# An embedding look-up and pairwise-interaction tower: order of mixed copies, place of the wide look-up, halved MLP products

## The edit

SyncE issues the mixed copies of the first two pairs of block 0 between the weight pieces, no longer behind all of them. The rounds of groups 2 and 3 change places, the turn of group 3 goes ahead of the rounds (in later blocks to the end of the block before), and the last six units of look-up (0, 2) go into round 0, in the shared bank. The wide look-up is done in blocks 0 and 2 instead of 0 and 3, so group 5 of block 3 is gathered and that of block 2 isn't; one-hot chunks, bites and MLP stages get new places in each block. In the last block the products of the MLP of block 2 are done in two halves of 256 columns, in rounds of their own. The centred values are copied to SBUF by ScalarE in all but the last norm, and the shared bank is free once the root is taken.

```diff
--- before.py
+++ after.py
@@ -34,7 +34,7 @@
 WIDE_GROUP = 5
 WIDE_TABLE_ROWS = 1250
 WIDE_CHUNKS = 10
-WIDE_BLOCKS = (0, 3)
+WIDE_BLOCKS = (0, 2)
 HOT_P = HOT_TABLE_ROWS // CHUNKS
 PARTS = 3
 SMALL = HOT + WIDE
@@ -68,7 +68,7 @@
     return [((a, x), (a, b), (a, x), (a, b)), ((b, y), (b, y), (b, b), (a, a))]
 
 
-ROUNDS = (cross(2) + paired(0) + cross(3) + paired(1) + cross(4) + cross(5) + paired(2) + cross(6) + cross(7) + paired(3) +
+ROUNDS = (cross(3) + paired(0) + cross(2) + paired(1) + cross(4) + cross(5) + paired(2) + cross(6) + cross(7) + paired(3) +
           cross(8) + cross(9) + paired(4))
 NR = len(ROUNDS)
 FIRST_ROUND = {g: min(i for i, units in enumerate(ROUNDS) for u in units if g in u)
@@ -99,86 +98,107 @@
     return HOT_GROUPS if k == WIDE_GROUP else k
 
 
+ACT_MADE = {(0, WIDE_GROUP): (0, 2, 4, 6, 8), (1, 0): range(7), (1, 1): range(7), (1, 2): range(7),
+            (2, 0): range(5), (2, 1): range(6), (2, 2): range(6), (2, WIDE_GROUP): (0, 1, 2, 3, 4),
+            (3, 0): range(5), (3, 1): (0, 1, 2, 4), (3, 2): range(6)}
+
+
 def act_made(b, k):
-    if k == WIDE_GROUP:
-        return (0, 1, 2, 3, 4, 6, 8) if b else (0, 2, 3, 5, 7, 9)
-    return () if b == 0 else tuple(range(7 if b == 1 else 5 if k == 0 else 6))
-
-
-def spread_out(ahead, k, first, sizes):
+    return ACT_MADE.get((b, k), ())
+
+
+def spread_out(b, k, first, sizes):
     at, places = 0, {}
     for i, size in enumerate(sizes):
-        places[first + i] = (ahead, k, at, at + size)
+        places[first + i] = (b, k, at, at + size)
         at += size
     assert at == PARTS * chunks(k)
     return places
 
 
...
-BITES_FIRST = {**spread_out(0, WIDE_GROUP, 3, (3, 3, 4, 4, 4, 4, 4, 4)),
-               **spread_out(1, 0, 12, (2, 2, 2, 2, 3, 2, 2, 2, 2, 3, 2)),
-               **spread_out(1, 1, 24, (2, 2, 2, 2, 3, 2, 2, 2, 2, 3, 2)),
-               **spread_out(1, 2, 36, (2, 2, 2, 2, 3, 2, 2, 2, 2, 3, 2))}
-BITES_LATER = {**spread_out(1, 0, 0, (2, 3, 3, 2, 3, 3, 2, 3, 3)),
-               **spread_out(1, 1, 30, (2, 3, 3, 2, 3, 3, 2, 3, 3)),
-               **spread_out(1, 2, 39, (2, 3, 3, 2, 3, 3, 2, 3, 3))}
-BITES_LAST = spread_out(0, WIDE_GROUP, 0, (3,) * 10)
...
-EQUALS_FIRST = (at_rounds(0, WIDE_GROUP, (3, 4, 6, 7), (1, 4, 6, 8)) + at_rounds(1, 0, (15,), (7,)) +
-                at_rounds(1, 1, (27,), (7,)) + at_rounds(1, 2, (39,), (7,)))
-EQUALS_LATER = (at_rounds(1, 0, (0, 2, 4), (5, 6, 7)) + at_rounds(1, 1, (21, 23), (6, 7)) +
-                at_rounds(1, 2, (40, 42), (6, 7)) + at_rounds(0, WIDE_GROUP, (1, 4, 6), (5, 7, 9)))
-TURNS_FIRST = {2: 3, 5: 4, 14: 6, 21: 7, 29: 8, 37: 9}
-TURNS_LATER = {1: 3, 5: 4, 9: 5, 16: 6, 22: 7, 30: 8, 38: 9}
-WIDE_LOW_AFTER = 1
-MLP_LATER = {10: "center", 11: "variance", 14: "normalize", 16: "up_0", 17: "up_1", 18: "up_2", 19: "up_3",
-             20: "middle_0_0", 21: "middle_0_1", 22: "middle_0_2", 23: "middle_0_3",
-             24: "middle_1_0", 25: "middle_1_1", 26: "middle_1_2", 27: "middle_1_3", 29: "out"}
-MLP_LAST = {12: "center", 13: "variance", 16: "normalize", 18: "up_0", 20: "up_1", 22: "up_2", 24: "up_3",
-            26: "middle_0_0", 28: "middle_0_1", 30: "middle_0_2", 32: "middle_0_3",
-            34: "middle_1_0", 36: "middle_1_1", 38: "middle_1_2", 40: "middle_1_3", 43: "out"}
-NORM_AFTER, NORM_AFTER_LAST = 13, 15
+def at_rounds(b, k, places, made):
+    return [(i, (b, k, c)) for i, c in zip(places, made, strict=True)]
+
+
+def by_act(b, k, places):
+    return at_rounds(b, k, places, act_made(b, k))
+
+
+def by_dve(b, k, places):
+    return at_rounds(b, k, places, [c for c in range(chunks(k)) if c not in act_made(b, k)])
+
+
+
+
+FIRST_UNITS = 18
+BITES = [
+    {0: (0, 2, FIRST_UNITS, PARTS * CHUNKS), **spread_out(0, WIDE_GROUP, 4, (3, 4, 4, 4, 5, 5, 5)),
+     **spread_out(1, 0, 13, (2, 2, 2, 2, 3, 2, 2, 2, 2, 3, 2)), **spread_out(1, 1, 25, (2, 2, 2, 2, 3, 2, 2, 2, 2, 3, 2)),
+     **spread_out(1, 2, 37, (2, 2, 2, 2, 3, 2, 2, 2, 2, 3, 2))},
+    {**spread_out(2, 0, 0, (2, 3, 2, 3, 2, 2, 3, 2, 3, 2)), **spread_out(2, 1, 12, (2,) * 12),
+     **spread_out(2, 2, 39, (2, 3, 2, 3, 2, 2, 3, 2, 3, 2))},
+    {**spread_out(2, WIDE_GROUP, 0, (4, 4, 4, 4, 4, 4, 3, 3)), **spread_out(3, 0, 8, (3,) * 8),
+     **spread_out(3, 1, 18, (3,) * 8), **spread_out(3, 2, 41, (3,) * 8)},
+    {}]
...
+EQUALS = [
+    by_dve(0, WIDE_GROUP, (3, 4, 5, 7, 8)) + by_dve(1, 0, (18,)) +
+    by_dve(1, 1, (27,)) + by_dve(1, 2, (39,)),
+    by_dve(2, 0, (0, 2, 4)) + by_dve(2, 1, (13, 18)) + by_dve(2, 2, (40, 43)),
+    by_dve(2, WIDE_GROUP, (0, 1, 2, 3, 4)) + by_dve(3, 0, (8, 9, 11)) + by_dve(3, 1, (13, 15, 18, 22)) +
+    by_dve(3, 2, (42, 44)),
+    []]
+
+TURNS_AFTER = [{6: (0, 4), 15: (0, 6), 21: (0, 7), 29: (0, 8), 37: (0, 9), 47: (1, 3)}] + [
+    {i: (b, g) for i, g in {5: 4, 10: 5, 16: 6, 22: 7, 30: 8, 38: 9}.items() if not (g == WIDE_GROUP and b in WIDE_BLOCKS)}
+    for b in range(1, BLOCKS)]
+for b in range(1, BLOCKS - 1):
+    TURNS_AFTER[b][47] = (b + 1, 3)
+WIDE_REST_AFTER, WIDE_MIDDLE_AFTER, WIDE_LOW_AFTER = 0, 1, 2
+
+MLP_AFTER = [
+    {},
+    {10: "center", 11: "variance", 16: "normalize", 24: "up_0", 25: "up_1", 26: "up_2", 27: "up_3",
+     28: "middle_0_0", 29: "middle_0_1", 30: "middle_0_2", 31: "middle_0_3",
+     32: "middle_1_0", 33: "middle_1_1", 34: "middle_1_2", 35: "middle_1_3", 37: "out_a", 38: "out_b"},
+    {16: "center", 17: "variance", 22: "normalize", 26: "up_0", 27: "up_1", 28: "up_2", 29: "up_3",
+     30: "middle_0_0", 31: "middle_0_1", 32: "middle_0_2", 33: "middle_0_3",
+     34: "middle_1_0", 35: "middle_1_1", 36: "middle_1_2", 37: "middle_1_3", 39: "out_a", 40: "out_b"},
+    {2: "center", 3: "variance", 8: "normalize", 10: "up_0_a", 11: "up_0_b", 12: "up_1_a", 13: "up_1_b", 14: "up_2_a",
+     15: "up_2_b", 16: "up_3_a", 17: "up_3_b",
+     18: "middle_0_0_a", 19: "middle_0_1_a", 20: "middle_0_2_a", 21: "middle_0_3_a",
+     22: "middle_0_0_b", 23: "middle_0_1_b", 24: "middle_0_2_b", 25: "middle_0_3_b",
+     26: "middle_1_0_a", 27: "middle_1_1_a", 28: "middle_1_2_a", 29: "middle_1_3_a",
+     30: "middle_1_0_b", 31: "middle_1_1_b", 32: "middle_1_2_b", 33: "middle_1_3_b", 35: "out_a", 36: "out_b"}]
+NORM_AFTER = [None, 14, 20, 7]
+
+IDS_AFTER = [{1: 5, 2: 6, 3: 7, 4: 8}, {1: 9, 3: 10, 4: 11}, {1: 12, 2: 13}, {}]
 LATER_ROWS_AFTER = 8
 COPY_H_AFTER = CONTRACT_LAG - 1
 M1, M2 = 4, 2
+HALF = BS // 2
 MLP_FILLS = ("center", "up_0", "up_1", "up_2", "up_3", "middle_0_3", "middle_1_3", "out")
 LAST_MLP_FILLS = ("center", "middle_0_3", "middle_1_3", "out")
 MISC_FILLS = ("center", "up_0", "up_1", "up_2", "up_3", "middle_0_0", "middle_1_0", "out")
 
 
...
+def part(stage):
+
+    if stage[-2:] == "_a":
+        return stage[:-2], slice(0, HALF), True, False
+    if stage[-2:] == "_b":
+        return stage[:-2], slice(HALF, BS), False, True
+    return stage, slice(0, BS), True, True
+
+
+LOOKUPS = [(0, k) for k in range(HOT_GROUPS)] + [places[i][0:2] for places in BITES for i in sorted(places) if places[i][2] == 0]
 LOOKUP_NO = {what: q for q, what in enumerate(LOOKUPS)}
 FIRST_CHUNK = [sum(chunks(k) for _, k in LOOKUPS[:q]) for q in range(len(LOOKUPS) + 1)]
 GATHERED_GROUPS = [[g for g in range(HOT_GROUPS, GROUPS) if (b, g) not in LOOKUP_NO] for b in range(BLOCKS)]
...
@@ -485,12 +494,14 @@
             load_hot_tables(WIDE_GROUP)
             load_dense(0)
             load_weights(1)
+            load_dense(1)
             load_hot_ids(HOT_GROUPS)
+            mix(0, 0)
             load_weights(2)
-            load_dense(1)
             load_hot_ids(HOT_GROUPS + 1)
+            mix(0, 1)
+            load_dense(2)
             load_weights(3)
-            load_dense(2)
             load_weights(4)
             for q in range(QUADS):
                 sp.dma_start(w1_sb[C * q:C * (q + 1), :], w1).then_inc(mlp_weights_in, 16)
@@ -500,9 +511,10 @@
             load_context(1)
             for b in range(BLOCKS):
                 for n in range(len(PAIRED)):
-                    mix(b, n)
-                    for q in ids_loaded_after(b, n):
-                        load_hot_ids(q)
+                    if (b, n) not in ((0, 0), (0, 1)):
+                        mix(b, n)
+                    if n in IDS_AFTER[b]:
+                        load_hot_ids(IDS_AFTER[b][n])
                 if b == 1:
                     load_context(2)
 
@@ -579,6 +591,8 @@
 
             def square_centered(b):
                 act.wait_ge(mlp_filled, mlp_count(b, "center"))
+                if b < BLOCKS - 1:
+                    act.activation(centered_sb[:, :], misc_ps[:, 0:LN], ACT.Copy).then_inc(centered_out, 1)
                 act.activation(sq_sb[:, :], misc_ps[:, 0:LN], ACT.Square).then_inc(squared, 1)
 
             def take_root(b):
...
@@ -647,23 +664,23 @@
             split_middle(2)
             evacuate_hot(0, 0)
             convert(2)
+            evacuate_hot(0, 1)
             act.wait_ge(vectors_in, 16)
             split_high(WIDE_GROUP)
-            evacuate_hot(0, 1)
```

(149 more changed lines are left out.)

3 lines of the change are left out of this document (removed).

## The computation

```python
e = jnp.stack([tbl_0[ids[:, 0]], ..., tbl_39[ids[:, 39]]], axis=1)   # [2048, 40, 32]
xi, xj = e[:, idx_i, :], e[:, idx_j, :]                              # 780 pairs
t = jnp.einsum('bpe,pef->bpf', xi, W)                                # W [780, 32, 32]
p = jnp.einsum('bpf,bpf->bp', t, xj)
h = p @ dense_w + dense_b                                            # [2048, 16]
mu = jnp.mean(h, axis=-1, keepdims=True)
var = jnp.mean(jnp.square(h - mu), axis=-1, keepdims=True)
z = (h - mu) * jax.lax.rsqrt(var + 1e-3) * gamma + beta
h = jnp.concatenate([z, dense_ctx], axis=1)                          # [2048, 32]
h = jnp.maximum(h @ W_top1 + b_top1, 0.0)                            # 512
h = jnp.maximum(h @ W_top2 + b_top2, 0.0)                            # 256
y = h @ W_top3                                                       # [2048, 1]
```

## Where the time went without the edit

| | us |
|---|---|
| median of 3 runs | 615.78 (613.37 to 616.55) |
| the profiled execution's own time | 616.25 |
| its span in the trace | 614.3 |
| TensorE matmul busy | 580.4 (94%) |
| VectorE busy | 528.8 (86%) |
| GpSimd busy | 401.2 (65%) |
| ScalarE busy | 312.8 (51%) |
| rounds of the first block, from 35.5 to 192.0 | 156.5 |
| granted clock from 40 to 60 us of the span | 0.50 |
| a round's matmuls in a steady stretch: t_ps x8, h_ps x8 | 1.07, 1.05 |
| look-up matmuls x16 (four units) in a steady stretch | 1.05 |

### One profiled run, no edit

One profiled execution on the slowest core, in us unless ns is written; L12 is line 12 of the kernel. 1 busy time (PEld: TensorE's weight loads), 2 busy tenths in 40 slices (PEclk: granted clock), 3 DMA queues, 4 the chain that ended last, 5 costly groups with the idle time before them and its releaser, 6 DMA issues.

```text
span 614.3 us, 11756 instructions
## 1 busy us (share of the span) xinstructions
PE 580.4 (94%) x4980; PEld 169.8 (28%) x4980; DVE 528.8 (86%) x499; ACT 312.8 (51%) x217; POOL 401.2 (65%) x421
## 2 busy tenths in 40 slices
PE   2990999999999999999999999999999999999997
PEld 0420233222223323222233323222223323322222
DVE  3960899999999998989999998989999998888882
ACT  4676329999996433309886414219885011000002
POOL 6777777777777777777777777777777777400000
PEclk9985899999999999999999999999999999999999
DMA  4598231412322220301232221311312120100100
GB/s 130 154 244 187 48 68 30 83 14 49 71 59 49 49 48 14 83 14 14 49 86 48 49 49 14 82 14 15 82 14 48 18 45 14 44 1 2 35 1 1
DMA packets 31468, 32.55 MB, mean 53 GB/s; under 512 B 9500, under 2 KB 25324, under 8 KB 31416
## 3 DMA queue, kind: packets, MB, share of 16 engines
q1 hardware_dynamic: 17352, 24.37, 15.6%
q0 software_dynamic: 13312, 6.84, 8.2%
q10 hardware_dynamic: 752, 0.60, 0.4%
HBM read 21.21 MB, written 0.07 MB: 35 GB/s over the span
## 4 chain that ended last, share of the span: by engine, by line
PE 88%; DVE 5%; SPq 3%; DMA 3%; issue 1%; ACT 0%; DVEq 0%
PE t_ps L831 38%; PE h_ps L844 31%; PE misc_ps L815 11%; PE misc_ps L868 3%; DVE products L711 3%; DMA windows<-windows 1%; PE misc_ps L893 1%; DMA products<-in_tbl 1%; PE t_ps L868 1%; PE misc_ps L878 1%; DVE one_hot L692 1%; SPq L472 1%; SPq L453 1%; SPq L477 0%; PE t_ps L815 0%
## 5 line engine op out<-in xcount | busy, mean ns | idle before, releaser
L711 DVE TENSOR_TENSOR products<-t_ps,windows 128x1024 f32<-128x1024 f32 x400 | 466.0, 1216 | 60.6 <-PE t_ps L831 40.3
L520 POOL DMA_INDIRECT x_rows<-in_cold_rows,ids_sb x416 | 400.6, 963 | 126.8 <-issue 126.6
L831 PE MATMUL t_ps<-windows,w_sb 32*128 32x512 f32 x1600 | 271.1, 643 | 18.2 <-DVE products L711 17.4
L844 PE MATMUL h_ps<-products,dw_sb 128*16 128x512 f32 x1600 | 211.8, 602 | 0.4 <-DVE products L711 0.4
L557 ACT ACTIVATE one_hot<-hot_ids_h,vectors_sb 125x2048 bf16<-125x2048 f16 x68 | 135.3, 1989 | 23.1 <-PE misc_ps L815 23.1
L563 ACT ACTIVATE one_hot<-one_hot 125x2048 bf16<-125x2048 bf16 x68 | 129.9, 1910 | 2.0
L831 PEld LDWEIGHTS t_ps<-windows,w_sb 32*128 32x128 f32 x1600 | 88.5, 183 | 145.2 <-DVE products L711 79.6
L815 PE MATMUL misc_ps<-one_hot,hot_parts 125*32 125x512 bf16 x960 | 70.1, 389 | 4.6 <-DVE hot_parts L682 4.6
L844 PEld LDWEIGHTS h_ps<-products,dw_sb 128*16 128x16 f32 x1600 | 26.2, 94 | 153.6 <-issue 78.0
L815 PEld LDWEIGHTS misc_ps<-one_hot,hot_parts 125*32 125x32 bf16 x960 | 28.1, 99 | 68.5 <-issue 55.3
L692 DVE TENSOR_SCALAR one_hot<-hot_ids_h,vectors_sb 125x2048 bf16<-125x2048 f16 x48 | 35.3, 763 | 7.7 <-ACT hot_ids_h L544 7.7
(11 more groups left out here) (47 smaller groups left out, 108.0 us busy)
## 6 DMA issues: line engine op xcount, KB each, us to landing
x_rows<-in_cold_rows,ids_sb POOLq DMA_INDIRECT x416
hot_ids_h<-hot_ids_dram SPq DMA_DIRECT2D x11, 512.0 KB, 5.3
windows<-windows SPq DMA_DIRECT2D x40, 128.0 KB
windows<-windows SPq DMA_DIRECT2D x80, 64.0 KB
products<-in_tbl SPq DMA_DIRECT2D x12, 125.0 KB
w_sb<-in_w_rows SPq DMA_DIRECT2D x1, 896.0 KB, 17.4
dw_sb<-in_dw SPq DMA_DIRECT2D x4, 216.0 KB
w_sb<-in_w_rows SPq DMA_DIRECT2D x1, 832.0 KB, 14.1
```

The source lines that it names most:

```text
L520: pool.indirect_dma_start(x_rows[:, g - HOT_GROUPS, t, :], None, cold_rows[:, :], bass.IndirectOffsetOnAxis(ap=rows_sb[:, b, g - HOT_GROUP ...
L711: dve.tensor_tensor(products[:, m % RING, :, :], t_ps[:, m % SLOTS, :, :], factor, ALU.mult).then_inc(multiplied, 1)
L831: last = pe.matmul(t_ps[:, m % SLOTS, at, :], w_sb[s * E:(s + 1) * E, i * P:(i + 1) * P], window(b, ROUNDS[i][s][0])[s * E:(s + 1) * E, :] ...
L844: last = pe.matmul(h_ps[QUAD * s:QUAD * s + D, :], dw_sb[:, GROUP * i + s, :], products[:, m % RING, in_slot(b, i, s // 2).index(s), :], s ...
```

## Timing with the edit

New time over old: 0.9624, so faster.

| | before | after |
|---|---|---|
| median, us | 615.32 | 591.85 (591.78 to 592.54) |
| span of the profiled execution | 614.3 | 590.1 |
| first block, from its first round to the copy of its sums | 35.5 to 192.0: 156.5 | 34.3 to 173.4: 139.1 |
| second block | 136.8 | 136.7 |
| third block | 137.2 | 140.2 |

The ratio to the kernel before is 0.9624, with a 95% interval of 0.9597 to 0.9651: 3.8% faster. 603 was forecast, with a range of 594 to 611.

The account below looks back on a forecast made before the run. The prediction took TensorE to set the time in the steady blocks. From 615.8 us it took 15.5 off for the start, added 7.9 in the third block and took 5.5 off in the last: 602.7, about 603 us, range 594 to 611.

Parts of the forecast that it names:

- Where the start loses, and that early copies mend it: First block: VectorE idles 18.17 us for copies behind all weights; issued at about 30 us, they are expected near 42.
- What would be left of the loss: First block: of about 23.5 us lost, about 8 us of wait and low clock stay, 15.5 saved.
- twelve matmuls in 4.34 us: First block's start: twelve matmuls take 4.34 us at a granted clock of 0.50 (1.2 GHz).
- That the moved look-up is paid in full, 7.9 us, because TensorE is full in the third block: Third block: thirty look-up units cost 7.9 us of TensorE, all paid, so the block goes from 137 to 145.
- The unit's price, 0.26 us: Wide look-up moved to the third block: each of its thirty units takes 0.26 us of TensorE.
- The last block: Last block: without the wide look-up and with halved products, 131.0 us becomes about 125.5, 5.5 saved.
- halves fill rounds evenly: Last block: halved products fill rounds evenly, where two rounds took 5.42 us; part of the 5.5 us saving.
- That GpSimd's row fetches keep over 10 us of slack: Row fetches of GpSimd: they keep over 10 us of slack.

## Review

### Why the direction was right and the size was not

The kernel went from 615.3 to 591.9 us. The main cause is the order of SyncE's DMAs in the first block. With the mixed copies put back behind all weights, and everything else of the change kept, the kernel took 611.2 us; its first block ended 18.6 us later, exactly where that of the kernel before ends, and VectorE waited 18.71 us for the copies again. Of the 24.2 us that the span lost, 18.6 are there by the end of the first block (17.4 in its rounds and 1.2 because they start earlier), the last block gives 8.5, and the third takes back 3.0.

**Where the start loses, and that early copies mend it: right.** The prediction read from the trace that VectorE idled 18.17 us for copies queued behind weights nobody needed yet. The Trainium skill ("DMA: Bandwidth & Descriptors", "Queues, rings and completion order") says that on each DMA engine the descriptors are consumed in ring order; the trace agrees with it as far as it goes: in the kernel before, the last of six copies inside SBUF, of 64 to 128 KB, landed 8.87 us after its issue, with the DMA engines busy in full while the copies were being issued (a share of 1.03 from 45.1 to 52.1 us) and at 0.75 until they had landed. With only the first pair early the kernel took 605.0 us and waited 5.74 us for the second pair, so both had to move.

**What would be left of the loss: mis-sized.** About 8 us of waiting and low clock were forecast to stay in the first block. In the trace TensorE waits 2.6 us there in all for VectorE (1.41 and 1.15), at full clock throughout. The forecast put the saving at 15.5 us; the first block ends 18.6 earlier. It had also read twelve matmuls in 4.34 us as the price of the low clock, but their first 1.9 us ran at 1.00: the clock fell at 40 us. That the profiled execution shows no low clock at all is in part luck: in three other kernels with the same first 40 us it was 0.50 for 3 to 7 us from about 41 on, and their first blocks ended 0.1 to 0.5 us later.

**That the moved look-up is paid in full, 7.9 us, because TensorE is full in the third block: wrong, and the largest miss.** Two things were wrong in it. The unit's price, 0.26 us, was the length of sixteen matmuls over four (1.05 us); twelve take 0.83, so the next four add 0.22, and from the starts of rounds with three and with four units a unit is 0.21, so thirty cost about 6.3 us of TensorE. And the third block grew by 3.0 us only. It had looked full (136.72 us busy in a window of 137.0), yet more than 3 us of TensorE's work went into it for nothing. The Trainium skill ("Perfetto Trace Analysis", its opening note) calls matmul busy time a bad metric of closeness to the limit because matmuls are pipelined; the trace agrees, with that 136.72 of 137.0 and room for more. The reading that fits is that a round takes the longer of TensorE's work (2.08 us plus what is added) and VectorE's (2.28 us plus what is added), so that added work is free up to the difference. VectorE got seven more compares in this block too, of about 0.75 us each, and one turn of 0.70 less, and how the 3.0 us divide between the two engines was not measured.

**The last block: right in kind, low in size.** It was forecast to give 5.5 us and gave 8.5. Whole products in place of halves cost 3.9 us there (two rounds 5.43 us instead of 5.00), where the forecast had only said that halves fill rounds evenly. Of the other 4.6, the look-up's going is 3.8: with it back, halves kept, that block took 126.4 us in place of 122.7. The last 0.8 was not traced.

**That GpSimd's row fetches keep over 10 us of slack: wrong, and it hid what the look-up's move is for.** The 416 fetches are issued from 3.8 to 529.5 us, 1.267 us each, 20.3 for a group of sixteen; in the kernel before, whose rounds run 18.6 us later, they go from 3.8 to 530.0. Their pace doesn't follow the rounds, and the rounds, 18.6 us earlier, catch up with them. With the wide look-up back in the last block, the third block's group 7 is the eighteenth to be fetched: 3.8 + 18 x 20.27 = 368.7 us, and VectorE could turn it only at 370.89, after waiting 3.60 us. TensorE idled 2.90 us with it, its clock fell to 0.50 for the next ten, and a multiply behind waited 4.23 us for TensorE's slower matmuls; the block took 144.9 us and the kernel 598.3. With the sixteen fetches of group 5 in that block left out as well, that block took 136.3 and the kernel 592.3 us, as the changed kernel does. So by the work of TensorE and VectorE the move, with the places of compares and MLP stages that go with it, is worth nothing (3.9 us more in the third block, 3.8 less in the last); its worth is that sixteen fetches fewer stand ahead of the third block's later groups, about 6 us. Before the change the same rows were turned at 387.98 and nobody waited. Even now slack is thin in the second block: its group 7, eleventh in the queue, is all issued by 3.8 + 11 x 20.27 = 226.8 and lands about 2.3 us later, and is turned at 230.99. That slack of about 2 us held: in the changed kernel this step of the forecast cost nothing.

### What to carry to other kernels

A wait for a small copy may be a wait for what is queued ahead of it on the same ring: order the loads by the round that needs them, and move every copy of the chain, as the gap goes to the next one left behind. Price added work by the distance between starts of rounds that have more and fewer units of it, against what the second engine needs for a round, never by an engine's busy share or by the length of a merged row. When the critical engines get faster, work out again when each engine of fixed pace delivers: here a kernel 20 us faster ran into its own row fetches, a wait of 3.60 us with the low clock behind it made a block 8.6 us longer, and only a change that looked unrelated kept the fetches ahead.

### What the runs showed of the hardware

The granted clock fell to 1.2 GHz not only in the long wait. In the kernel before it was 0.50 from 40 us on, when TensorE had only had gaps of 0.8 and 0.6 us since 34 us. The changed kernel kept 1.00 there, but with whole products in the last block, the same instructions up to that place, it was granted less:

```profile
38.00:42.00 4.00, 2.59 (x8) 0.41 (x6) 4.00 (x4) 3.97 (x3) 3.22 (x3) 0.81 0.95 291
42.00:46.00 4.00, 4.00 (x18) 0.66 (x16) 3.10 (x3) 4.00 (x4) 3.09 (x4) 0.50 1.05 246
```

The first block of that run ended 0.5 us later (173.93 against 173.40). So the low clock near 40 us comes and goes between executions of the same stretch, and costs little. In the kernel before it stayed at 0.50 through the long wait and up to 67.3 us, 6.3 us after VectorE had its copies: four matmuls took 2.08 us there (at 62.27), and 1.13 in the changed kernel (at 40.53).

The low clock also followed a wait of a few microseconds. With the wide look-up back in the last block and all fetches kept, TensorE idled 2.90 us in the third block, was granted 0.50 from 373 to 383 us, and then 1.00 again.
